# A Mamba layer on one core: TensorE's matmul groups in smaller pieces, C rows by transpose, slots and banks planned anew

### What is the reference?

```python
xz = x @ in_proj_w.T + in_proj_b
xi, z = jnp.split(xz, 2, axis=-1)                      # 512 features each
xi = jax.nn.silu(causal_depthwise_conv(xi, width=4))   # in short
x_dbl = xi @ x_proj_w.T
dt = x_dbl[..., :DT_RANK]                              # 16
B = x_dbl[..., DT_RANK:DT_RANK + D_STATE]              # 16
C = x_dbl[..., DT_RANK + D_STATE:]                     # 16
delta = jax.nn.softplus(dt @ dt_proj_w.T + dt_proj_b)
A = -jnp.exp(A_log)
def step(h, inp):
    d_t, B_t, C_t, u_t = inp
    dA = jnp.exp(d_t[..., None] * A)
    h = dA * h + (d_t * u_t)[..., None] * B_t[:, None, :]
    y = jnp.einsum('bdn,bn->bd', h, C_t)
    return (h, y)
y = ys.transpose(1, 0, 2) + xi * Dp
y = y * jax.nn.silu(z)
mamba = y @ out_proj_w.T
# h0: the group-normalised x
h1 = layer_norm(h0 + mamba)                            # with gains and offsets, as the next ones
h2 = relu(h1 @ ffn1_w.T + ffn1_b) @ ffn2_w.T + ffn2_b
out = x + h0 + transpose(layer_norm(layer_norm(h1 + h2)))
```

### What was edited?

- The C rows had a projection of their own: 16 matmuls with `u` as weights. Now the weights of C stand in columns 32 to 47 of `w_x`, which were padding, so that the x projection writes C to rows 32 to 47 of `xd`; four transposes at step 51 bring them to the token layout (`turn_c`).
- Groups of matmuls on TensorE are cut into pieces of one or two (with the two identity matmuls or the bias row), and each piece has a step of its own. A group's semaphore is raised by its last piece.
- The transposes of x and their scaling ("early") are done at the end of the period before, and the load of x waits for the store of the chunk four before it. `xres` is kept at steps 37 and 39 of a chunk's own scan instead of 0 and 1 of the next.
- Steps on ScalarE, GpSimd and VectorE are moved to match, and the use of the three shared banks is put in a new order.

```diff
+C0 = 32
...
-G_XT, G_XI, G_Z, G_XD, G_C, G_DT = 0, 2, 6, 10, 11, 12
+G_XT, G_XI, G_Z, G_XD, G_DT, G_C = 0, 2, 6, 10, 11, 15
...
-                    (w_x[:, :, :], wx.rearrange("(j p) m -> p j m", p=P)),
-                    (w_c[:, :, :], wc.rearrange("(j p) m -> p j m", p=P)),
+                    (w_x[:, :, 0:C0], wx.rearrange("(j p) m -> p j m", p=P)[:, :, 0:C0]),
+                    (w_x[:, :, C0:C0 + NS], wc.rearrange("(j p) m -> p j m", p=P)),
+                    (w_x[:, :, C0 + NS:], wx.rearrange("(j p) m -> p j m", p=P)[:, :, C0 + NS:]),
...
             def load_x(c):
-                wait_both(sp, (front_mm, after(c, -1), GF, G_XI),
-                          (stored, after(c, -3), 32, 0))
+                wait(sp, front_mm, after(c, -1), GF, G_XI)
+                wait(sp, stored, after(c, -4), 32, 32)
                 i, k = c
                 sp.dma_start(xt[:, :, :], x_tok[2 * i + k]).then_inc(x_in, 16)
...
-        BANK_USE = ([("end", E_R, 1), ("front", G_XT, 1), ("front", G_XT + 1, 1), ("back", K_YT, 2), ("back", K_YT + 1, 0),
-                     ("front", G_XI, 1), ("back", K_YT + 2, 2), ("back", K_YT + 3, 0), ("front", G_XI + 1, 2),
-                     ("front", G_XI + 2, 0), ("front", G_XI + 3, 1), ("front", G_Z, 2), ("front", G_Z + 1, 0),
-                     ("front", G_Z + 2, 2), ("front", G_Z + 3, 1), ("back", K_OUT, 2), ("back", K_OUT + 1, 0),
-                     ("end", E_N3T, 1), ("end", E_N3T + 1, 1), ("front", G_XD, 1), ("front", G_C, 2),
-                     ("front", G_DT, 0), ("front", G_DT + 1, 1), ("back", K_N1T, 2), ("back", K_N1T + 1, 0),
-                     ("front", G_DT + 2, 1), ("back", K_FF1, 2), ("front", G_DT + 3, 0), ("back", K_FF1 + 1, 1),
-                     ("back", K_FF1 + 2, 2), ("back", K_FF1 + 3, 0), ("back", K_FF2, 2), ("back", K_FF2 + 1, 0)])
+        BANK_USE = ([("end", E_R, 1), ("front", G_XI, 1), ("front", G_XI + 1, 1), ("back", K_YT, 2), ("back", K_YT + 1, 0),
+                     ("back", K_YT + 2, 2), ("back", K_YT + 3, 0), ("front", G_XI + 2, 2), ("front", G_XI + 3, 1),
+                     ("front", G_Z, 0), ("front", G_Z + 1, 2), ("front", G_Z + 2, 0), ("front", G_Z + 3, 1),
+                     ("back", K_OUT, 2), ("back", K_OUT + 1, 0), ("end", E_N3T, 1), ("end", E_N3T + 1, 1),
+                     ("front", G_XD, 1), ("front", G_DT, 1), ("back", K_N1T, 2), ("front", G_DT + 1, 1),
+                     ("back", K_N1T + 1, 0), ("front", G_DT + 2, 1), ("back", K_FF1, 2), ("front", G_DT + 3, 1),
+                     ("back", K_FF1 + 1, 0), ("front", G_C, 1), ("back", K_FF1 + 2, 2), ("back", K_FF1 + 3, 0),
+                     ("back", K_FF2, 2), ("early", G_XT, 1), ("back", K_FF2 + 1, 0), ("early", G_XT + 1, 1)])
         BANK_OF = {(kind, k): b for kind, k, b in BANK_USE}
...
+            READ = {"early": front_read, "front": front_read, "back": back_read, "end": end_read}
+            OFFSET = {"early": 2, "front": 1, "back": -1, "end": -2}
...
-            def in_proj(c, j):
-                g = G_XI + j
+            def in_proj(c, g, f):
+
+                if g in (G_XI, G_Z) and f == 0:
+                    wait(pe, xn_set, c, FB, FB)
+                if f == 0:
+                    bank_free("front", g, c)
+                j = g - G_XI
+                mm = pe.matmul(bank("front", g), w_in[:, f, j * P:(j + 1) * P], xn[:, par(c), f, :],
+                               start=(f == 0), stop=(f == FB - 1))
+                if f == FB - 1:
+                    mm.then_inc(front_mm, 1)
+
+            def x_proj(c, j):
+
                 if j == 0:
-                    wait(pe, xn_set, c, FB, FB)
-                bank_free("front", g, c)
-                for f in range(FB):
-                    mm = pe.matmul(bank("front", g), w_in[:, f, j * P:(j + 1) * P], xn[:, par(c), f, :],
-                                   start=(f == 0), stop=(f == FB - 1))
-                mm.then_inc(front_mm, 1)
-
-            def x_proj(c, part):
-
-                if part == 0:
                     wait(pe, silu_set, c, 2, 1)
                     bank_free("front", G_XD, c)
-                for j in (2 * part, 2 * part + 1):
-                    mm = pe.matmul(bank("front", G_XD)[0:96 + R, :], w_x[:, j, :], u[:, par(c), j, :],
-                                   start=(j == 0), stop=(j == JB - 1))
-                if part == 1:
+                mm = pe.matmul(bank("front", G_XD)[0:96 + R, :], w_x[:, j, :], u[:, par(c), j, :],
+                               start=(j == 0), stop=(j == JB - 1))
+                if j == JB - 1:
                     mm.then_inc(front_mm, 1)
 
-            def c_proj(c):
-
+            def turn_c(c):
+
+                wait(pe, xd_set, c, 1, 1)
                 bank_free("front", G_C, c)
                 for q in range(Q):
-                    for j in range(JB):
-                        mm = pe.matmul(bank("front", G_C)[:, q * NS:(q + 1) * NS], u[:, par(c), j, q * P:(q + 1) * P],
-                                       w_c[:, j, :], start=(j == 0), stop=(j == JB - 1))
+                    mm = pe.transpose(bank("front", G_C)[:, q * NS:(q + 1) * NS], xd[C0:C0 + NS, q * P:(q + 1) * P],
+                                      ident[C0:C0 + NS, C0:C0 + NS])
                 mm.then_inc(front_mm, 1)
 
...
-            def out_proj(c, q):
+            def out_proj(c, q, half):
 
                 g, r = q // 2, q % 2
-                if r == 0:
+                if r == 0 and half == 0:
                     wait(pe, gated, c, JB, JB)
                     wait(pe, xres_set, c, FB, FB)
                     bank_free("back", K_OUT + g, c)
                 dst = back_bank(K_OUT + g)
-                for j in range(JB):
+                for j in (2 * half, 2 * half + 1):
                     pe.matmul(dst[:, r * DM:(r + 1) * DM], u[:, par(c), j, q * P:(q + 1) * P], w_out[:, j, :],
                               start=(j == 0), stop=False)
-                for f in range(FB):
-                    mm = pe.matmul(dst[:, r * DM + f * P:r * DM + (f + 1) * P], xres[:, f, q * P:(q + 1) * P], ident,
-                                   start=False, stop=(f == FB - 1))
-                if r == 1:
-                    mm.then_inc(back_mm, 1)
+                if half == 1:
+                    for f in range(FB):
+                        mm = pe.matmul(dst[:, r * DM + f * P:r * DM + (f + 1) * P], xres[:, f, q * P:(q + 1) * P],
+                                       ident, start=False, stop=(f == FB - 1))
+                    if r == 1:
+                        mm.then_inc(back_mm, 1)
 
...
-            def ffn1(c, m):
-                wait(pe, h1_set, c, FB, FB)
-                bank_free("back", K_FF1 + m, c)
-                for f in range(FB):
-                    mm = pe.matmul(back_bank(K_FF1 + m), w_f1[:, f, m * P:(m + 1) * P], h1[:, f, :],
-                                   start=(f == 0), stop=(f == FB - 1))
-                mm.then_inc(back_mm, 1)
-
-            def ffn2(c, q):
+            def ffn1(c, m, f):
+                if f == 0:
+                    wait(pe, h1_set, c, FB, FB)
+                    bank_free("back", K_FF1 + m, c)
+                mm = pe.matmul(back_bank(K_FF1 + m), w_f1[:, f, m * P:(m + 1) * P], h1[:, f, :],
+                               start=(f == 0), stop=(f == FB - 1))
+                if f == FB - 1:
+                    mm.then_inc(back_mm, 1)
+
+            def ffn2(c, q, half):
 
                 g, r = q // 2, q % 2
-                if r == 0:
+                if r == 0 and half == 0:
                     wait(pe, ff_set, c, MB, MB)
                     bank_free("back", K_FF2 + g, c)
                 dst = back_bank(K_FF2 + g)
-                for m in range(MB):
+                for m in (2 * half, 2 * half + 1):
                     pe.matmul(dst[:, r * DM:(r + 1) * DM], ff[:, m, q * P:(q + 1) * P], w_f2[:, m, :],
                               start=(m == 0), stop=False)
-                pe.matmul(dst[:, r * DM:(r + 1) * DM], ones[0:1, :], b_f2, start=False, stop=False)
-                for f in range(FB):
-                    mm = pe.matmul(dst[:, r * DM + f * P:r * DM + (f + 1) * P], h1[:, f, q * P:(q + 1) * P], ident,
-                                   start=False, stop=(f == FB - 1))
-                if r == 1:
-                    mm.then_inc(back_mm, 1)
+                if half == 0:
+                    pe.matmul(dst[:, r * DM:(r + 1) * DM], ones[0:1, :], b_f2, start=False, stop=False)
+                else:
+                    for f in range(FB):
+                        mm = pe.matmul(dst[:, r * DM + f * P:r * DM + (f + 1) * P], h1[:, f, q * P:(q + 1) * P], ident,
+                                       start=False, stop=(f == FB - 1))
+                    if r == 1:
+                        mm.then_inc(back_mm, 1)
 
...
+            XI_AT = (2, 3, 8, 9, 16, 17, 18, 19)
+            YT_AT = (10, 11, 13, 14)
+            Z_AT = (20, 21, 22, 23, 24, 25, 26, 27)
```

(136 more changed lines are left out.)

### Where does the old version spend its time?

One profiled execution on the slowest core, in us unless ns is written; L12 is line 12 of the kernel. 1 busy time (PEld: TensorE's weight loads), 2 busy tenths in 40 slices (PEclk: granted clock), 3 DMA queues, 4 the chain that ended last, 5 costly groups with the idle time before them and its releaser, 6 DMA issues.

```text
span 9354.4 us, 111806 instructions
## 1 busy us (share of the span) xinstructions
PE 7461.8 (80%) x34344; PEld 4788.1 (51%) x34344; DVE 7982.4 (85%) x9948; ACT 5795.7 (62%) x8532; POOL 6933.6 (74%) x6468
## 2 busy tenths in 40 slices
PE   5778888788878888778888787887787887888886
PEld 4445555455545555455555555555455555555554
DVE  5888888888888888888888888888888889888886
ACT  2666666666666666666666666666666666666664
POOL 1677777777777777777777777777777777777776
PEclk8899989999999999999889999999999899999998
DMA  5111111111111111111111111111111111111111
GB/s 174 39 41 39 44 37 44 41 39 44 41 41 44 41 39 44 43 40 44 37 44 41 39 46 39 41 44 41 39 44 43 40 44 37 44 45 38 44 39 30
DMA packets 414744, 415.35 MB, mean 44 GB/s; under 512 B 280114, under 2 KB 347059, under 8 KB 414148
## 3 DMA queue, kind: packets, MB, share of 16 engines
q1 hardware_dynamic: 414148, 408.19, 14.2%
HBM read 372.48 MB, written 35.65 MB: 44 GB/s over the span
## 4 chain that ended last, share of the span: by engine, by line
PE 37%; DVE 24%; ACT 18%; issue 16%; POOL 4%; DMA 1%; DVEq 1%; SPq 0%; ACTq 0%; POOLq 0%
DVE h L1029 11%; PE ps L507 9%; DVE y L1042 8%; PE ps L539 5%; ACT ps L736 5%; PE ps L515 4%; PE ps L463 4%; PE ps L473 3%; POOL dbu L862 3%; PE ps L570 2%; PE ps L483 2%; ACT hs L745 2%; PE ps L491 2%; DVE st L1074 2%; ACT u L696 1%
## 5 line engine op out<-in xcount | busy, mean ns | idle before, releaser
L862 POOL TENSOR_TENSOR dbu<-du,bb 128x512 f32<-128x512 f32 x4096 | 5172.2, 1274 | 1516.7 <-DVE h L1029 1499.5
L736 ACT ACTIVATE ps<-delta,a_neg 128x512 f32<-128x512 f32 x4096 | 2814.4, 691 | 2589.9 <-DVE h L1029 2575.8
L1029 DVE TENSOR_TENSOR_SCAN h<-ps,carry,dbu 128x512 f32<-128x512 f32 x3072 | 3871.1, 1272 | 356.7 <-ACT ps L736 354.3
L507 PE MATMUL ps<-cst,h 128*128 128x128 f32 x16384 | 2726.1, 299 | 1774.1 <-ACT hs L745 1006.7
L507 PEld LDWEIGHTS ps<-cst,h 128*128 128x128 f32 x16384 | 2029.8, 153 | 3273.4 <-ACT hs L745 1265.8
L1042 DVE SCALAR_TENSOR_TENSOR y<-ps,cs,y 128x512 f32<-128x512 f32 x2880 | 2110.0, 733 | 691.3 <-PE ps L507 688.7
L1029 DVE TENSOR_TENSOR_SCAN h<-ps,dbu 128x512 f32<-128x512 f32 x1024 | 1228.0, 1211 | 154.5 <-ACT ps L736 120.9
L515 PE MATMUL ps<-hs,cst 128*128 128x512 f32 x2048 | 1137.7, 639 | 0.0
L463 PE MATMUL ps<-xn,w_in 128*128 128x512 f32 x2048 | 1074.3, 651 | 2.5 <-DVE v L1016 1.6
L745 ACT ACTIVATE hs<-ps,cs 128x512 f32<-128x512 f32 x1024 | 687.0, 671 | 9.9 <-PE ps L507 9.9
L870 POOL COPY carry<-h 128x4 f32<-128x4 f32 x768 | 145.7, 190 | 592.8 <-DVE h L1029 592.6
(11 more groups left out here) (102 smaller groups left out, 7674.3 us busy)
## 6 DMA issues: line engine op xcount, KB each, us to landing
bb<-b_rows SPq DMA_DIRECT2D x512, 512.0 KB, 3.6
xt<-in_x SPq DMA_DIRECT2D x64, 512.0 KB, 5.3
xw<-in_x SPq DMA_DIRECT2D x128, 256.0 KB, 5.2
out<-xt SPq DMA_DIRECT2D x128, 256.0 KB, 3.1
u<-in_x SPq DMA_DIRECT2D x8, 2048.0 KB, 8.2
sz<-in_x SPq DMA_DIRECT2D x8, 2048.0 KB, 11.0
b_rows<-xd SPq DMA_DIRECT2D x64, 32.0 KB, 3.8
w_in<-in_win_t SPq DMA_DIRECT2D x1, 1024.0 KB
```

Of the source, the lines that this page charges most:

```text
L507: mm = pe.transpose(turned_bank(n, q)[:, j * P:(j + 1) * P], state(c, n)[:, j, q * P:(q + 1) * P], ident)
L736: act.activation(decay_bank(s), delta[:, par(c), j, :], ACT.Exp, scale=a_neg[:, j, n:n + 1]).then_inc(da_set, 1)
L862: pool.tensor_tensor(dbu[:, n % 2, j, :], du[:, j, :], bb[:, g % 2, r, :], ALU.mult).then_inc(dbu_set, 1)
L1029: dve.tensor_tensor_scan(state(c, n)[:, j, :], decay_bank(s), dbu[:, n % 2, j, :], 0.0 if at_start(c) else carry[:, n, j:j + 1], ALU.mult, ...
```

### What were the times without the change?

| | before |
|---|---|
| time, median of 3 (lowest to highest) | 9360.36 us (9350.65 to 9362.3) |
| profiled execution: its time, and its span in the trace | 9356.22 us, 9354.4 us |
| mean granted TensorE clock | 0.917 |
| TensorE matmul / weight load busy | 7461.8 us (80%) / 4788.1 us (51%) |
| VectorE busy | 7982.4 us (85%) |
| ScalarE busy | 5795.7 us (62%) |
| GpSimd busy | 6933.6 us (74%) |
| transposes of `h` (L507) | 16384 of mean 299 ns, 2726.1 us |
| C projection (L483) | 2048 of mean 261 ns, 234.3 us |
| chain of waits, by engine | PE 37%, DVE 24%, ACT 18%, issue 16%, POOL 4% |

### What happened to the run time?

The edit saved 4.4% of the run time.

| | before | after |
|---|---|---|
| time, median of 4 | 9359.39 us | 8943.48 us (8940.01 to 8948.96) |
| ratio to before, 95% interval | | 0.9558 (0.9541 to 0.9574) |
| span of the profiled execution | 9354.4 us | 8947.2 us |
| mean granted TensorE clock | 0.917 | 0.941 |
| TensorE matmul busy | 7461.8 us | 7033.3 us (79%) |

What follows compares the result with a forecast made beforehand. VectorE, busy 7982 of 9354 us, was taken as the bound, losing 688.7 us to TensorE's transposes and 475.2 us to ScalarE's decay. 9360 - 145 (C projection) - 150 (pieces) = 9065 us, between 8880 and 9260, faster with 0.88.

Steps and rivals of the forecast that it cites:

- the right wait: VectorE before additions into y, waiting for TensorE's transposes of h: 688.7 us, the wait the change was said to act on.
- C rows: forecast 145 us: C projection, 3.48 us, replaced by four transposes estimated at 1.2 us: 2.3 us a chunk returned, 145 us over 64 chunks.
- Pieces: forecast 150 us gained: TensorE groups cut to one or two matmuls: bursts halve, a good quarter of the 540 us wait left goes, 150 us.
- it hardly falls: TensorE's total work, claimed to hardly fall, given beside the dense chunk steps 38 to 63 in estimating the pieces' 150 us.
- off the path: Work moved a chunk earlier costs nothing, since x is loaded at step 48 and first read at 59; no gain counted.
- ScalarE's decay: forecast no change: VectorE's 475.2 us wait before scans for ScalarE's decay stays, as silu and softplus are left as they were.
- The way to the slower side: Pieces wait on banks 0 and 1, holding back transposes of h 5 us more a chunk: about 9390 us; slower 0.08.

### Why the prediction came out, and which terms of it were wrong

The forecast, faster, at 9065 us between 8880 and 9260, held: the kernel takes 8943 us. It named the right wait: VectorE's instructions are unchanged at 7982.4 us busy, and the gain is its wait for the transposes of `h` on TensorE, 688.7 us before and 223.9 us after. What it said of where that gain comes from was right in direction for one term only, and that the sum came near is in part luck: of its two terms one was half as large as measured and the other had the wrong sign, and the largest part was put at nothing.

**The main cause.** Two parts of the change make the kernel faster: the new plan of steps and banks and the C rows out of spare columns of the x projection. The plan alone, with whole groups at the step of their first piece and the C projection of before, took 8946.1 us against 9345.4, 399 us less. This plan also moves the C projection from step 40 to step 51, under softplus. The C rows alone, in the old plan, took 9053.7 us against 9345.4, 292 us less. Together, with whole groups, they give 8830.0 us. (In the change itself the groups are cut and complete one step later than in the plan as it was run alone.) They overlap, since in the new plan the C rows bring only 116 us more (8946 to 8830).

**C rows: forecast 145 us, measured 292 us alone.** The step that failed is the price: I took the C projection by its own duration, 3.48 us less 1.2 us for the transposes, times 64. The four transposes took 0.42 us, not 1.2, and in the old plan the C projection cost 4.6 us a chunk, more than its own 3.6 us. ScalarE, in order, stood 2.85 us before the copy of the C rows, with the decays of the next scans behind that copy (183.3 us over the span). And behind the C projection TensorE's granted clock fell from 1.00 to 0.50, the lower of its two levels, in 60 of 64 chunks; in the chunk read the dt projection and the transposes of `h` behind it ran for 5 to 6 us at that lower level, where with the C rows by transposes they ran at 1.00. How the 292 us divide between the two is not shown.

**Pieces: forecast 150 us gained, measured a loss.** The step "the pieces halve bursts, so a good quarter of the wait goes" failed. With the groups whole again at the step where the first piece stood, the changed kernel takes 8830.0 us, 114 us less than with the pieces. VectorE's wait for the transposes is 33 us shorter with the pieces, but a cut group is complete one step later. ScalarE's copy, which stands one step behind, then waits for it (301.3 us for the first FFN product instead of 19.5), and the decays behind that copy come late: 133 us more wait there. Cutting the groups alone, in the kernel before, took 9474.3 us against 9345.4, 129 us more, with the same two signs: 130 us less wait for transposes, 137 us more for the decay. There TensorE also stood 270.7 us, instead of 1.6, before pieces of the input projection whose bank was not yet free, so that loss is not the later completion alone. In the changed kernel that wait is 6.3 us. Against whole groups that complete as late as the last piece, the pieces are far better: with the groups whole at the last piece's step the kernel took 9603.0 us. In these runs the completion of a group against the step that reads it weighed more than the length of its run. Pieces begun a step earlier, complete when the whole group was, were not tried. TensorE's busy time, of which I said that it hardly falls, went from 7461.8 to 7033.3 us, the 234 us of the C projection among them.

**The new plan: forecast nothing, measured 399 us.** I called the moved steps "off the path" and looked only at whether x lands in time. A step, though, sets for each engine how long it stands in order before its neighbour's result, and where TensorE's work falls relative to VectorE's other stops. One such case is shown: at step 51, under softplus and its two table loads, the whole C projection put back into the changed kernel (3.71 us) costs 49 us in all, because VectorE stands 3.97 us for ScalarE there; in four pieces at steps 51 to 54, two of them behind that stop and the last one step ahead of its copy, it costs 148 us. The table load takes 1.28 us here each time. The Trainium skill gives about 1283 ns for the load itself in "ScalarE: Activation LUTs", section "What ACT_TABLE_LOAD costs", and the trace agrees. The section adds a drain of about 1380 ns to each switch; here load, softplus and load follow one another within 0.02 us, and no such gap shows. Since the C rows bring 292 us in the old plan and 116 in the new, about 176 us of the plan's 399 hang on the C projection, which the plan moves; that is a difference of differences and not a run of its own. Of the 116 us that are left of its price, 104 show as VectorE's wait for transposes (361 against 257 us), and behind the C projection the clock falls in 44 of 64 chunks there too; that the fall is their cause is likely, not shown. Which moved step or bank brings the other 220 us was not tried.

**ScalarE's decay: forecast no change, measured 57 us more wait.** The step was that silu and softplus are left as they were. They are, but the copies that stand ahead of the decays now wait for cut groups; with whole groups at the first piece's step the wait is 400 us, 76 us below that of the kernel before.

**Rivals that fell.** That the amount of TensorE work counts wherever it stands: with the C projection in one piece and in four the work is the same and the times are 99 us apart. That the higher clock of the changed kernel (0.941 against 0.917) is the cause: the plan alone is 399 us faster at 0.902, a lower mean clock than before, and the kernel of 8830 us runs at 0.925. That rules out the mean only: with the C rows by transposes a stretch at the lower level goes away together with the wait, as said above. The way to the slower side, pieces waiting for a bank and holding back the transposes of `h` by 5 us a chunk, did not come about in the change; it did with the groups cut in the old plan, where those waits are 270.7 us, 4.2 us a chunk.

### What carries over to other kernels?

In a loop where every engine runs a fixed list in order, price a move of a work item by three questions, not by its duration alone: is it complete a full step before the item that reads it, which instructions stand behind that reader on its engine, and does the item fall under a stop that is there anyway. Before cutting a group, check that its last piece does not complete later than the whole did and that its first piece finds its bank free. A stop such as the 4.5 us of softplus and its two table loads on ScalarE is a place for one long run on TensorE. When a change bundles a plan with a trick, run the plan alone: here the plan was most of it and one of the tricks cost 114 us.

### What did the runs show of the hardware?

Taking 234 us of matmuls out of the kernel before raised the clock at which others ran: the mean went from 0.917 to 0.930, and the stretch behind the x projection from 0.69 to 1.00. Two falls have to be told apart. The x projection ran mostly at the lower level in both kernels (means of 0.66 and 0.62), after TensorE had stood 3.71 and 3.77 us waiting for ScalarE's table loads and silu, and then the clock came back. The second fall, absent with the C rows by transposes, came with TensorE busy: behind the C projection, 32 records of 128x16, the clock went from 1.00 to 0.50 in 60 of 64 chunks. With the same matmuls in four pieces, in the changed kernel, it fell among them in 32 of 64 chunks, each time behind a pause of TensorE and never with TensorE busy throughout. A busy TensorE is thus not enough to keep the clock; what in the C projection lets it fall was not tried. The mean clock does not rank kernels, though: the plan alone, 4.3% faster than before, has 0.902.
